# Moving the second half's patch products for the second pixel group ahead of the third group, in a vision tower on eight cores

## The chip, the cores and the metric

The kernel runs on the eight cores of one Trainium2 chip. Each core takes 8 of the 64 images and does the whole computation for them, with no exchange between cores. The metric is the time on the device in microseconds (us) of the slowest core. Before the change it is 194.11 us, the median of three runs (193.81 to 194.95).

## The reference

Each 96 x 96 image with 3 channels is cut into 6 x 6 patches of 16 x 16, which makes 36 tokens of 768 numbers. One matrix takes them to 256 numbers. Two residual layers follow:

```
h = patches @ W.T + b                                  # (64, 36, 768) -> (64, 36, 256)
h = h + attention(layernorm(h))                        # 16 heads of 16, rotary positions, softmax
h = h + experts(layernorm(h))                          # router: top 2 of 8; each expert is an attention of its own
layernorm(x) = (x - mean(x)) / sqrt(var(x) + 1e-5)     # over the 256 numbers of a token
```

The change is in the first line and in how it overlaps with the first layernorm.

## The kernel before, in words

A core holds its 288 tokens (8 images of 36) with the 256 features on the partitions, as two chunks m = 0 and 1 of 128. The tokens are treated in two halves u = 0 and 1 of 144. The 768 numbers of a patch are six blocks c of 128, and h[m, u] is the sum of six products in one PSUM bank: `patches(u, m, c)` is one matmul, 128 x 128 weights times 144 columns. Banks 0 and 1 (called proj in the trace) take the first half, banks 6 and 7 (valb) the second. `add_patches(u, m, lo, hi)` issues the products c = lo to hi - 1 and signals `patch_done` behind the sixth.

Pixels and weights come in three groups of blocks, `TOK_GROUPS = ((0, 1), (1, 3), (3, FC))` with FC = 6. The pixels are loaded by ScalarE's queue, the weights by SyncE's; the two DMAs of a group raise one semaphore, on which TensorE waits (`tok_loaded[k]`). While TensorE waits it runs `keep_warm`, matmuls on constants whose results are never read.

Behind the products of the first half a chain starts that is handed between three engines, in an order written out by hand for each of them:
- ScalarE adds the bias and writes h (`keep_patches`, L848).
- TensorE forms the mean over the features with a matmul on a constant matrix (`mean`, two matmuls at L325 into mxb), VectorE subtracts it (`center`, L921), ScalarE squares (`square`, L690).
- TensorE forms the variance, four matmuls of a single column (`variance`, L325 into scb). ScalarE takes the root (`root`, L694), VectorE the reciprocal and puts it on a diagonal (`deviation`, L932 and L926).
- TensorE spreads it over the partitions (`replicate`, L351), VectorE multiplies (`scale`, L938), and the products for queries and keys start (`rope_qk`, L325).

The second half follows behind it with the same steps; `mean(0, 1)` is issued right behind `replicate(0, 0)`. ScalarE's order in this place is: h for the two chunks of half 0, the square, h of chunk 0 of half 1, the root, h of chunk 1 of half 1, the second square.

Of the kernel before, what the change touches and what calls it, by code (L numbers as in the profile page):

```python
# [44 lines left out]
FC = CHANNELS * PATCH * PATCH // P  # L45
UNITS = 2
# [47 lines left out]
def build(nc, pixels, tokW, w_attn, wqkv, wout, table, out):  # L94
    with ExitStack() as ctx:
# [82 lines left out]
        bank = [*proj, mxb[:, 0], mxb[:, 1], scb[:, 0], scb[:, 1], *valb]  # L178
# [11 lines left out]
        TOK_GROUPS = ((0, 1), (1, 3), (3, FC))  # L190
# [128 lines left out]
        def _(pe):  # L319
# [13 lines left out]
            def mean(n, u):  # L333
                if n == 0:
                    wait(("h_ready", KC * (u + 1)))
                else:
                    wait(("out_added", u + 1))
                product(bank[NORM_BANKS[n, u][0]][:, 0:HALF], [(mean_d[:], h[:, c, half(u)]) for c in range(KC)]).then_inc(S["mean_done"], 1)

            def variance(n, u):  # L340

                wait(("squared", UNITS * n + u + 1))
                o = bank[NORM_BANKS[n, u][1]]
                for t in range(NT // 2):
                    at = u * HALF + t * RT
                    last = product(o[0:RT, t:t + 1], [(sq[:, c, at:at + RT], mean_d[:, 0:1]) for c in range(KC)])
                last.then_inc(S["var_done"], 1)
# [249 lines left out]
            def keep_warm(o, count):  # L597

                for _ in range(count):
                    mm(o[:, 0:P], mean_d[:], mean_r[:], start=True, stop=True)  # L600
# [4 lines left out]
            def patches(u, m, c):  # L605
                return mm(bank[PATCH_BANKS[u][m]][:, half(u)], tokw[:, c, chunk(m)], xpix[:, c, half(u)], start=(c == 0), stop=(c == FC - 1))  # L606

            def add_patches(u, m, lo, hi):
                for c in range(lo, hi):
                    last = patches(u, m, c)  # L610
                if hi == FC:
                    last.then_inc(S["patch_done"], 1)

            for k, (lo, hi) in enumerate(TOK_GROUPS):
                pe.wait_ge(tok_loaded[k], 32)
                for u in range(UNITS if k == 0 else 1):
                    for m in range(KC):
                        add_patches(u, m, lo, hi)
                if hi < FC:  # L620
                    keep_warm(bank[3], 5 if k == 0 else 4)
            lo, hi = TOK_GROUPS[1]
            add_patches(1, 0, lo, hi)
            mean(0, 0)
            add_patches(1, 0, hi, FC)
            add_patches(1, 1, lo, hi)
            variance(0, 0)
            add_patches(1, 1, hi, FC)

            wait(("h_ready", KC + 1))  # L630
            replicate(0, 0)
# [744 lines left out]
```

## Time and profile before

| | |
|---|---|
| median of three runs | 194.11 us (193.81 to 194.95) |
| the profiled execution | 193.71 us |
| its span, slowest core (core 5) | 191.5 us |
| spans of the eight cores | 187.5 to 191.5 us |
| mean granted TensorE clock, by core | 0.985 to 0.997 |
| TensorE busy, slowest core | 169.2 us, 88% of the span |
| ScalarE, VectorE, GpSimd busy | 115.2, 134.0 and 115.5 us |

The span of a core is the time from its first to its last instruction. A row of a timeline is a run of like instructions: start, how long from the first start to the last end, engine, line, operation, tile written and tiles read, and the count.
### The profile page before, as it was taken

To read this page: it belongs to the slowest core of one execution; us is meant where nothing else is said; L and a number is where in the kernel's file an instruction comes from. 1 tells how busy PE (TensorE), PEld (TensorE's weight loads), DVE (VectorE), ACT (ScalarE), POOL (GpSimd) and SP (SyncE) were. 2 spreads that over 40 slices of the span, in tenths; PEclk is the share of its full clock that TensorE was granted. 3 is DMA by queue.
4 is the path that set the end of the run, shared out by engine and by line. 5 is a ranking of instruction groups with operands and counts; after the bars stand their busy time and mean duration, and the time that the engine had idled before them with its cause. 6 is when DMAs were issued, how large, how long until landed. Compare 5 with 4: busy or idle time off the path is not lost.

```text
span 191.5 us, 8991 instructions; the slowest of 8 cores (187.5 to 191.5 us)
## 1 busy us (share of the span) xinstructions
PE 169.2 (88%) x3952; PEld 138.1 (72%) x3952; DVE 134.0 (70%) x302; ACT 115.2 (60%) x247; POOL 115.5 (60%) x141
## 2 busy tenths in 40 slices
PE   7869997788989999799898899899988999998980
PEld 6769875568778777577776687677866787885670
DVE  0002776656445687978975869979987788999782
ACT  3012654764796799866777679557845867652120
POOL 8200255740222227766599869999986976963831
PEclk9979999999999999999999999999999999999997
DMA  6849950000000140320200643123540002010002
GB/s 146 255 106 273 323 206 3 5 3 2 3 0 3 21 150 0 113 58 5 58 3 5 176 120 89 53 63 108 147 113 8 3 3 89 5 33 5 3 3 62
DMA packets 7061, 13.54 MB, mean 71 GB/s; under 512 B 1256, under 2 KB 2800, under 8 KB 7024
## 3 DMA queue, kind: packets, MB, share of 16 engines
q1 hardware_dynamic: 6592, 12.09, 22.1%
q10 hardware_dynamic: 432, 0.88, 1.8%
q8 instruction: 31, 0.51, 1.1%
q14 instruction: 6, 0.05, 0.1%
HBM read 12.67 MB, written 0.30 MB: 68 GB/s over the span
## 4 chain that ended last, share of the span: by engine, by line
PE 61%; DVE 13%; ACT 8%; issue 5%; DMA 5%; POOL 4%; ACTq 1%; DVEq 0%; POOLq 0%
PE proj L325 26%; PE scb L469 6%; PE valb L503 5%; DMA xpix<-in_pixels 5%; PE scb L457 4%; PE mxb L446 4%; POOL maxdiag L1283 3%; PE valb L491 3%; PE proj L397 3%; ACT VP L769 3%; DVE rowmax L974 3%; PE valb L325 2%; DVE rsum L987 2%; DVE KM L965 2%; PE valb L606 2%
## 5 line engine op out<-in xcount | busy, mean ns | idle before, releaser
L1283 POOL TENSOR_TENSOR maxdiag<-rowmax,ct 128x288 bf16<-128x288 f32 x72 | 47.9, 687 | 47.3 <-DVE rowmax L974 46.9
L974 DVE TENSOR_REDUCE rowmax<-mxb 128x8 f32<-128x288 f32 x72 | 29.5, 451 | 15.2 <-PE mxb L446 14.9
L987 DVE RECIPROCAL rsum<-valb 128x144 f32<-128x144 f32 x35 | 36.8, 1050 | 4.2 <-PE valb L491 4.0
L778 ACT ACTIVATE probs<-scb 128x576 f32<-128x576 f32 x36 | 23.5, 654 | 24.4 <-PE scb L469 24.3
L325 PE MATMUL proj<-x_hi,w_hi 128*128 128x288 f32 x84 | 27.4, 327 | 3.1 <-issue 1.4
L1274 POOL TENSOR_TENSOR w_lo<-wx,w_hi 128x512 fp32r<-128x512 f32 x21 | 26.5, 1278 | 0.0
L469 PE MATMUL scb<-QM,kf 32*36 32x72 f32 x1152 | 24.6, 222 | 0.7 <-issue 0.7
L325 PE MATMUL proj<-x_lo,w_hi 128*128 128x288 f32 x84 | 24.8, 295 | 0.0
L325 PE MATMUL proj<-x_hi,w_lo 128*128 128x288 f32 x84 | 24.6, 293 | 0.0
L965 DVE TENSOR_SCALAR KM<-kf,ct 128x288 bf16<-128x288 f32 x32 | 19.5, 649 | 4.6 <-ACT kf L716 3.7
L325 PEld LDWEIGHTS proj<-x_hi,w_hi 128*128 128x128 f32 x84 | 15.7, 187 | 8.3 <-issue 5.0
L769 ACT ACTIVATE VP<-proj 36x256 f32<-36x256 f32 x48 | 19.1, 398 | 4.0 <-PE proj L397 3.4
L469 PEld LDWEIGHTS scb<-QM,kf 32*36 32x36 f32 x1152 | 19.1, 108 | 1.7 <-issue 1.3
L457 PE MATMUL scb<-maxdiag,same_slot 128*128 128x288 bf16 x72 | 16.2, 291 | 3.5 <-POOL maxdiag L1283 2.9
L503 PE MATMUL valb<-probs,VP 128*32 128x36 f32 x1152 | 17.0, 201 | 1.5 <-ACT probs L778 0.9
L503 PEld LDWEIGHTS valb<-probs,VP 128*32 128x32 f32 x1152 | 13.0, 111 | 5.6 <-ACT probs L778 2.1
L707 ACT ACTIVATE QM<-proj,qbm,ct 128x288 f32<-128x288 f32 (+1 forms) x32 | 16.6, 575 | 0.0
L491 PE MATMUL valb<-probs,ct 128*32 128x144 f32 x280 | 16.4, 294 | 0.0
L325 PEld LDWEIGHTS proj<-x_lo,w_hi 128*128 128x128 f32 x84 | 15.8, 188 | 0.1
L325 PEld LDWEIGHTS proj<-x_hi,w_lo 128*128 128x128 f32 x84 | 15.8, 188 | 0.0
L446 PEld LDWEIGHTS mxb<-KM,QB 32*64 32x64 bf16 x576 | 7.8, 104 | 9.2 <-issue 8.5
L705 ACT ACTIVATE QB<-proj,ct 128x288 bf16<-128x288 f32 (+1 forms) x16 | 7.8, 487 | 10.3 <-PE proj L325 10.3
(167 smaller groups left out, 318.6 us busy)
## 6 DMA issues: line engine op xcount, KB each, us to landing
wx<-in_wqkv SPq DMA_DIRECT2D x15, 256.0 KB, 2.8
wx<-in_wqkv SPq DMA_DIRECT2D x3, 768.0 KB, 11.7
wo<-in_wout SPq DMA_DIRECT2D x8, 256.0 KB, 3.9
gate_all<-gate_dram SPq DMA_DIRECT2D x8, 144.0 KB, 3.8
w<-in_w_attn SPq DMA_DIRECT2D x2, 512.0 KB, 7.3
xpix<-in_pixels ACTq DMA_DIRECT2D x1, 432.0 KB, 9.4
tokw<-in_tok_W SPq DMA_DIRECT2D x1, 384.0 KB, 7.3
ct<-in_table SPq DMA_DIRECT2D x1, 375.0 KB, 9.2
```

What stands on the lines that cost most here:

```text
L325: last = mm(o, lhsT, rhs, start=(k == 0), stop=(k == len(pairs) - 1))
L457: mm(scb[:, c, 0:NH * T], same_slot[:], maxdiag[:, k % 2, c].rearrange("p h t -> p (h t)"), start=True, stop=False)
L469: last = mm(pair_columns(scb[positions(j), c, 0:NH * T])[:, g, i], kf[at, s % 2, g, image(n)], QM[at, s % 2, g, :, image(n)], start=False, ...
L491: last = mm(o[tile(x, g), HT:2 * HT].rearrange("p (c i t) -> p c i t", c=KC, i=2), const("ones_slot"), probs[:, k % 2].rearrange("k c (g x ...
L503: last = mm(o[tile(x, g), image(2 * c + i)], VP[:, s % 2, 2 * p + i, g * HH + 2 * c + x].rearrange("k d j -> k (d j)"), probs[:, k % 2, c, ...
L769: last = act_f(dst, src, ACT.Copy)
L778: act_f(probs[:, k % 2].rearrange("p c h t -> p c (h t)"), scb[:, :, 0:NH * T], ACT.Exp, scale=HD ** -0.5)\
L965: last = v.tensor_scalar(KM[:, s % 2, chunks, x, tokens], kf[:, s % 2, chunks, tokens], xmask[:, x:x + 1], None, ALU.mult)
L974: v.tensor_reduce(rowmax[:, k % 2, c], mxb[:, c, 0:NH * T].rearrange("p (h t) -> p h t", t=T), AX, ALU.max)\
L987: v.reciprocal(rsum[:, k % 2], (bank[2] if at_end else valb[k % 2])[:, HT:2 * HT]).then_inc(S["rsum_ready"], 1)
L1274: g_.tensor_tensor(w_lo[:, t], wx[:, (s - 1) % WQ, t], w_hi[:, t], ALU.subtract).then_inc(S["w_lo_ready"], 1)
L1283: g_.tensor_tensor(maxdiag[:, k % 2, c], rowmax[:, k % 2, c].unsqueeze(2).to_broadcast([P, NH, T]), const("negdiag").unsqueeze(1).to_broad ...
```

## The change

Before, TensorE took both halves of the first pixel group when it came, but of the second and the third group only the first half; behind the second group it ran four keep-warm matmuls. The second half's products of these two groups stood behind, between the steps of the first half's layernorm. Now both halves of the second group are taken as soon as it has come, which is four products on real data where the four keep-warm matmuls stood. The second half's products of the third group remain behind, three before `mean(0, 0)` and three between it and `variance(0, 0)`. The name `lo, hi` keeps the bounds of the last group out of the loop. No load, no wait and no other engine's code is changed.

```diff
             for k, (lo, hi) in enumerate(TOK_GROUPS):
                 pe.wait_ge(tok_loaded[k], 32)
-                for u in range(UNITS if k == 0 else 1):
+                for u in range(UNITS if hi < FC else 1):
                     for m in range(KC):
                         add_patches(u, m, lo, hi)
-                if hi < FC:
-                    keep_warm(bank[3], 5 if k == 0 else 4)
-            lo, hi = TOK_GROUPS[1]
+                if k == 0:
+                    keep_warm(bank[3], 5)
             add_patches(1, 0, lo, hi)
             mean(0, 0)
-            add_patches(1, 0, hi, FC)
             add_patches(1, 1, lo, hi)
             variance(0, 0)
-            add_patches(1, 1, hi, FC)
```

TensorE's instructions around the wait for the third group, before and now, with the semaphores that a row waits on (L600 is `keep_warm`, L606 `patches`, proj the first half, valb the second):

```order
 L606 MATMUL proj<-xpix,tokw 128x144 [waits tok_loaded1]
 L606 MATMUL proj<-xpix,tokw 128x144 x3
-L600 MATMUL mxb<-mean_r,mean_d 128x128 x4
+L606 MATMUL valb<-xpix,tokw 128x144 x4
 L606 MATMUL proj<-xpix,tokw 128x144 [waits tok_loaded2]
 L606 MATMUL proj<-xpix,tokw 128x144 x5
-L606 MATMUL valb<-xpix,tokw 128x144 x2
+L606 MATMUL valb<-xpix,tokw 128x144 x3
```

Four products of the second half went ahead of the wait for the third group. Between the first half's last product and the mean there are three instead of two.

The rows that follow on TensorE, from the first half's mean (L325 into mxb) over its variance (into scb) and its replicate (L351) to the second half's mean, before:

```order
L325 MATMUL mxb<-h,mean_d 128x144
L606 MATMUL valb<-xpix,tokw 128x144 x5
L325 MATMUL scb<-mean_d,sq 72x1 [waits squared]
L325 MATMUL scb<-mean_d,sq 72x1 x3
L606 MATMUL valb<-xpix,tokw 128x144 x3
L351 MATMUL valb<-rdiag,ones 128x144 [waits diag_ready,h_ready]
L325 MATMUL mxb<-h,mean_d 128x144 [waits h_ready]
```

and now:

```order
L325 MATMUL mxb<-h,mean_d 128x144
L606 MATMUL valb<-xpix,tokw 128x144 x3
L325 MATMUL scb<-mean_d,sq 72x1 [waits squared]
L325 MATMUL scb<-mean_d,sq 72x1 x3
L351 MATMUL valb<-rdiag,ones 128x144 [waits diag_ready,h_ready]
L325 MATMUL mxb<-h,mean_d 128x144 [waits h_ready]
```

Of the eight products that stood behind the mean, three are left, all ahead of the variance. Nothing stands between the variance and the replicate.

## Rows read from the trace of the kernel before

**Rows 1.** The page: its first line, and a line of its DMA issues.
```profile
span 191.5 us, 8991 instructions; the slowest of 8 cores (187.5 to 191.5 us)
...
w<-in_w_attn SPq DMA_DIRECT2D x2, 512.0 KB, 7.3
```

**Rows 2.** Timeline of TensorE, core 0: start, length, engine, line, what, count.
```profile
11.04 1.74 PE L606 MATMUL proj<-xpix,tokw 128*128 128x144 f32 x12 [1.42 <-DMA xpix<-in_pixels]
12.61 0.65 PE L606 MATMUL valb<-xpix,tokw 128*128 128x144 f32 x4
13.25 0.76 PE L325 MATMUL mxb<-h,mean_d 128*128 128x144 f32 x4
13.84 1.39 PE L606 MATMUL valb<-xpix,tokw 128*128 128x144 f32 x10
15.07 0.64 PE L325 MATMUL scb<-mean_d,sq 128*72 128x1 f32 x8
15.57 0.98 PE L606 MATMUL valb<-xpix,tokw 128*128 128x144 f32 x6
16.68 0.48 PE L351 MATMUL valb<-rdiag,ones 72*128 72x144 f32 x2
17.02 0.76 PE L325 MATMUL mxb<-h,mean_d 128*128 128x144 f32 x4
...
17.83 1.15 PE L325 MATMUL mxb<-xn,w 128*128 128x144 f32 x8
```

**Rows 3.** Timeline of ScalarE, core 0, the same stretch.
```profile
12.81 0.38 ACT L848 ACTIVATE h<-proj,ct 128x144 f32<-128x144 f32 x1 [0.29 <-PE proj L606]
14.53 0.44 ACT L690 ACTIVATE sq<-xn 128x288 f32<-128x288 f32 x1 [1.33 <-DVE xn L921]
...
15.74 0.26 ACT L694 ACTIVATE std<-scb,ct 72x2 f32<-72x2 f32 x1 [0.50 <-PE scb L325]
16.59 0.38 ACT L848 ACTIVATE h<-valb,ct 128x144 f32<-128x144 f32 x1 [0.58 <-PE valb L606]
```

**Rows 4.** Timeline of TensorE, core 5.
```profile
8.12 1.05 PE L600 MATMUL mxb<-mean_r,mean_d 128*128 128x128 f32 x8
11.13 2.61 PE L606 MATMUL proj<-xpix,tokw 128*128 128x144 f32 x12 [1.95 <-DMA xpix<-in_pixels]
13.53 1.16 PE L606 MATMUL valb<-xpix,tokw 128*128 128x144 f32 x4
14.49 1.03 PE L325 MATMUL mxb<-h,mean_d 128*128 128x144 f32 x4
...
16.58 0.64 PE L325 MATMUL scb<-mean_d,sq 128*72 128x1 f32 x8
```

**Rows 5.** The list of cores: span and mean granted clock.
```profile
core 3: 190.4 us, clock 0.989
...
core 5: 191.5 us, clock 0.985
```

**Rows 6.** Timeline of TensorE, core 7, the third group's first products.
```profile
10.62 1.74 PE L606 MATMUL proj<-xpix,tokw 128*128 128x144 f32 x12 [1.74 <-DMA xpix<-in_pixels]
```

**Rows 7.** Timeline of VectorE, core 0, scaling of the first half.
```profile
17.20 0.46 DVE L938 TENSOR_TENSOR xn<-xn,valb 128x288 f32<-128x288 f32 x1 [0.67 <-PE valb L351]
```

**Rows 8.** Busy time by stretch, core 0: stretch, length, then each engine's busy us.
```profile
14.60:17.00 2.40, 2.27 (x22) 2.02 (x20) 0.47 (x2) 1.28 (x4) 0.00 (x0) 1.00 1.05 389
```

**Rows 9.** Busy time by stretch, core 2.
```profile
26.00:29.00 3.00, 1.53 (x51) 0.84 (x50) 2.46 (x7) 2.31 (x6) 2.61 (x4) 1.00 0.03 11
```

**Rows 10.** Timeline of TensorE, core 2, from the second pair's scores.
```profile
29.30 1.19 PE L469 MATMUL scb<-QM,kf 32*36 32x72 f32 x32
...
50.62 0.41 PE L457 MATMUL scb<-maxdiag,same_slot 128*128 128x288 bf16 x2
```

**Rows 11.** The same two rows of core 4.
```profile
29.34 0.71 PE L469 MATMUL scb<-QM,kf 32*36 32x72 f32 x32
...
49.48 0.41 PE L457 MATMUL scb<-maxdiag,same_slot 128*128 128x288 bf16 x2
```

## The prediction

> **What bounds the kernel now.** I read four views: the page's first line for the slowest core, the list of cores, the timelines of the first 25 us, and the clock column of the stretches. The program ends with its slowest core: 191.5 us, while another core ends at 187.5 [rows 1]. The profiled execution took 193.71 us, so 2.2 us lie around the span; the median of the three timed runs is 194.11, 0.4 above. I work out spans and add 2.6 for the number that is compared.
>
> The change lies in the first 20 us of each core. In the pattern of core 0 [rows 2], TensorE waits for the third part of the pixels and starts on it at 11.04. What follows is a chain through three engines. I count in passes, as the trace does: each fp32 matmul is two. Ten passes of a patch product go from 13.84 to 15.07, 0.123 us each. The twelve for the first half end their issue at 12.61. Then come four passes of the second half, and at 13.25 the mean of the first half. That is not TensorE's limit: ScalarE writes the last half-chunk of h from 12.81 to 13.19 [rows 3], and four passes from 12.61 are issued by 13.10. VectorE centres, ScalarE squares until 14.97 (14.53 + 0.44), the variance starts at 15.07, ScalarE takes the root at 15.74, VectorE builds the diagonal, and the replicate starts at 16.68. The patch passes of the second half fill the holes of that chain. Core 5, the slowest, runs the same pattern slower: its passes between 13.53 and 14.49 take 0.24 each instead of 0.123 [rows 4], and its mean granted clock is 0.985 [rows 5]. TensorE there was at the lower of its two levels, 1.2 GHz, for a stretch after having waited 1.95 us for pixels. From the first pass on the third part to the variance core 5 needs 5.45 us (11.13 to 16.58), core 0 4.03: 1.42 us lost.
>
> **Ahead of the wait.** The four keep-warm matmuls are eight passes and last 1.05 us (core 5, 8.12 to 9.17) [rows 4]. Eight real passes of 144 columns last at most 8 x 0.123 + 0.16, some 1.15 us, the 0.16 being what a pass lasts beyond its issue (the four from 12.61 last 0.65 = 4 x 0.123 + 0.16). TensorE then still waits 1.85 us for the pixels in core 5 and 1.64 in core 7, whose wait is 1.74 now [rows 4, 6]. The added work costs nothing; without that cover (pixels already there) it would cost 0.1.
>
> **Between the pixels and the mean.** On the path nothing leaves: the four passes that were taken out of this place stood beside ScalarE's write. Now all six of the remaining passes for chunk 0 stand there, so the mean can be issued at 12.61 + 6 x 0.123 = 13.35, 0.10 later than 13.25. But today it stops for h: its four passes take 0.59 (13.25 to 13.84) where four unstopped take 0.49. Its last pass then comes at the same time, 13.84 - 0.12. Centre, square and variance stay: **0.00 us**. At the lower level (core 5) the six passes take 6 x 0.24 and the mean starts at 14.97 instead of 14.49; part of its passes then fall behind the clock's return at about 15.2, so that the variance is later by about 0.2. Bounds for this step: 0 and +0.48.
>
> **Between the mean and the replicate.** Ten passes stood between mean and variance, now six; six stood behind the variance, now none. The variance waits for the squares (14.97) and the replicate for the diagonal (16.68), so neither comes earlier. TensorE idles instead: from 14.58 (13.84 + 6 x 0.123) to 15.02 and from 15.57 to 16.68, apart from tails. Cost on the chain 0.00; a first pass behind a wait is up to 0.10 dearer, as the mean shows, so I keep 0 to +0.1.
>
> **Behind the replicate** there is one gain. The second half's mean waits at 17.02 for h of chunk 1, which ScalarE can start only when the last six passes are through: 16.59, until 16.97 [rows 3]. In the changed kernel the patches are ready before the root; ScalarE does this write at 16.00 and is done at 16.38. The mean then follows the replicate: 16.68 + 0.20 (its two passes last 0.48, one alone 0.12 + 0.16) + 0.12 = 17.00, and without a stop it takes 0.49 instead of 0.59. VectorE is free at 17.66 (17.20 + 0.46) [rows 7], just in time for it. The rope product, now 0.81 behind the mean's start, then comes 0.71 behind 17.00, at 17.71 instead of 17.83: **-0.12 us**. This is next held by the scaling on VectorE, which lets no more go. The sum of the chain is 0.00 + 0.00 - 0.12 = -0.12 us, between -0.12 and +0.2. Everything behind is unchanged and starts so much sooner.
>
> **What the sum leaves out is the clock.** From 14.6 to 17.0 core 0 has TensorE busy for 2.27 of 2.40 us [rows 8]. After the change there remain the tail of the last patch pass (0.16), the variance (0.64, passes of one column each) and the replicate with the start of the mean (0.33): some 1.1 of 2.4. How the clock takes such a stretch is to be seen in the same trace. In core 2 TensorE is busy 1.53 of 3.00 us from 26 to 29 [rows 9], its work in small pieces between waits, and at 29.30 its 32 score passes last 1.19 us, against 0.71 for the same passes in core 4, which starts them at 29.34 [rows 10, 11]. So the clock fell without one long wait, on one core and not on the other. Core 2 reaches the same later block at 50.62, core 4 at 49.48: price 50.62 - 29.30 - (49.48 - 29.34) = 1.18 us. In the stretch behind the new hole TensorE sets much of the chain (mean, four products of rope and values), so I take from 1.18 to 1.42 us, the two measured prices; as the work there is as dense as in core 5, I take 1.3. Bounds: 0 (clock stays) and 1.42. The Trainium skill ("TensorE: Matmul & The Clock Gate", section "A second HAM failure mode: psum-queue depth-cycling") says that short idle times between groups of matmuls, if frequent, are enough for the clock to swing between its levels. By that rule the new holes are paid for on every core that meets them, by the measured word of core 2 only on some. It is the rule that speaks against this change.
>
> Only the slowest core counts. Core 5 at 191.5 already holds one such loss; core 3, with none in its front, ends at 190.4 [rows 5]. One loss on a core like core 3 gives 190.4 - 0.12 + 1.3 = 191.6, which is today's span. The loss gets commoner, but the maximum over eight cores moves little until two fall on the same core.
>
> **The rivals.**
> 1. *One loss on the slowest core, as now, more often* (forecast). 191.6 to 191.7 + 2.6 = 194.3 us. For: rows 8 to 11. Against: one-column passes may count as work for the clock. Chance 0.42.
> 2. *Nothing but the chain*: the passes fill a wait, but no end of a chain stood on them, and the change does not do what it says. 194.11 - 0.12 = 194.0 us. For: the writes of h, squares and diagonal are the last to arrive at each place. Chance 0.25.
> 3. *The first loss goes and none comes.* The wait in core 5 shrinks from 1.95 to 1.85 us or less, towards core 7's 1.74, at which the clock stayed at 2.4 GHz (its twelve passes last 1.74 us against 2.61 [rows 4, 6]). Core 5 would end 1.42 earlier, or somewhat less, as the rope weights land 7.3 us after an issue near 11.2 [rows 1]; core 3 becomes the last: 190.4 - 0.12 + 2.6 = 192.9 us. Against: the new hole comes with it. Chance 0.08.
> 4. *Slower: two losses on one core.* The place is the hole between variance and replicate, 15.57 to 16.68; the clock falls behind it on a core that also falls at the pixel wait or near 29. Core 5: 191.5 + 0.1 + 1.2 to 1.3 = 192.9; core 3 with the new loss and core 2's: 190.3 + 1.3 + 1.18 = 192.8. Plus 2.6: 195.4 us. It decides once about half of the cores fall in the new stretch, for then a core with two is nearly always among eight. Chance 0.25.
>
> **How the numbers follow.** The forecast is that of the likeliest, 194.3 us. About what a measurement of this kernel can tell from no change is 0.5%, 1.0 us: faster is under 193.1, slower over 195.1. Rivals 1 and 2 lie between (0.67), rival 3 is faster (0.08), rival 4 slower (0.25). The range goes from rival 3's 192.9 to just over rival 4's 195.4: 193.0 to 195.6; some of either tail is left outside. The likeliest case alone has 193.8 to 194.8.
>
> **What would show it.** Right if in an undisturbed core the mean's first pass comes 2.3 us behind the first on the third part, the variance at 4.0 as today, TensorE idle about 0.4 and 1.1 us around it, ScalarE's last write of h right behind the root, and the rope product 0.12 earlier relative to those pixels. The clock column says the rest: cores that fall between 17 and 19 us are rival 1 or 4, and two stretches in the slowest core are rival 4. I am wrong on the mechanism if the variance comes clearly earlier or later in an undisturbed core, and on the clock if no core falls there and the time still rises, or if it falls in all eight.

## The result: half a per cent slower, and the profile after

The changed kernel takes 195.34 us (median of 22 runs, 194.23 to 198.74); the kernel before, run beside it as often, 194.24. The ratio is 1.0048, with a 95% interval of 1.0027 to 1.0070. Repeated in a later experiment it is 1.0034 (1.0000 to 1.0068). So it is slower, by about 0.9 us. The medians take in all runs; the ratios leave out those in which one die or both ran visibly slower, whatever the kernel. The profiled execution took 195.58 us; its page, the first line and the row of TensorE's clock in 40 slices:

```profile
span 193.3 us, 8975 instructions; the slowest of 8 cores (187.6 to 193.3 us)
...
PEclk9997897999999999999999999999999999999997
```

The slowest core (core 7) has two dents in the clock, at slices 4 and 5 (14 to 24 us) and at slice 7 (29 to 34). The list of cores:

```profile
core 0: 191.1 us, clock 0.981
...
core 4: 187.6 us, clock 0.993
...
core 6: 191.3 us, clock 0.975
core 7: 193.3 us, clock 0.977
```

An undisturbed core first, core 4, in which the clock stayed up over all of this stretch. This is its timeline of TensorE, the stretch that rows 2 show of core 0 before (start, length, engine, line, what, count, idle time before with its releaser):

```profile
8.83 1.14 PE L606 MATMUL valb<-xpix,tokw 128*128 128x144 f32 x8
10.33 1.74 PE L606 MATMUL proj<-xpix,tokw 128*128 128x144 f32 x12 [0.35 <-DMA xpix<-in_pixels]
11.90 0.90 PE L606 MATMUL valb<-xpix,tokw 128*128 128x144 f32 x6
12.64 0.66 PE L325 MATMUL mxb<-h,mean_d 128*128 128x144 f32 x4
13.13 0.90 PE L606 MATMUL valb<-xpix,tokw 128*128 128x144 f32 x6
14.32 0.68 PE L325 MATMUL scb<-mean_d,sq 128*72 128x1 f32 x8 [0.29 <-ACT sq L687]
15.97 0.48 PE L351 MATMUL valb<-rdiag,ones 72*128 72x144 f32 x2 [0.97 <-DVE rdiag L923]
16.29 0.66 PE L325 MATMUL mxb<-h,mean_d 128*128 128x144 f32 x4
16.78 0.38 PE L600 MATMUL valb<-mean_r,mean_d 128*128 128x128 f32 x2
17.00 1.25 PE L325 MATMUL mxb<-xn,w 128*128 128x144 f32 x8
18.09 0.62 PE L325 MATMUL scb<-mean_d,sq 128*72 128x1 f32 x8
```

From the first pass on the third pixel group to the replicate it takes 15.97 - 10.33 = 5.64 us, and so it did in [rows 2] (16.68 - 11.04). The chain through the engines did not move. Two holes opened in TensorE, of 0.29 and 0.97 us, the first ended by the squares and the second by the diagonal.

Then a core in which the clock fell. Core 7 by stretch; behind the stretch and its length come the busy us of TensorE and the other engines, and the last but two is the granted clock:

```profile
14.60:17.00 2.40, 1.14 (x12) 0.91 (x11) 0.46 (x2) 1.21 (x4) 0.00 (x0) 1.00 1.00 236
17.50:20.00 2.50, 2.50 (x12) 2.50 (x12) 0.65 (x2) 0.44 (x1) 0.00 (x0) 0.50 1.03 347
31.00:34.00 3.00, 2.83 (x90) 2.07 (x90) 1.10 (x3) 0.65 (x1) 0.45 (x2) 0.50 0.02 5
```

TensorE is busy for 1.14 of 2.40 us, where core 0 had 2.27 before [rows 8], and right behind it the clock is at 0.50, 1.2 GHz. At 31 us it falls again. Cores 0, 1, 3 and 5 fell there too, between 29 and 34 us, without having fallen behind the hole; with core 7 that is five cores, where the kernel before had two (2 and 6). No run here tells whether the change causes these falls too. In core 6 it fell once behind the hole and stayed low:

```profile
18.00:20.00 2.00, 2.00 (x11) 2.00 (x10) 0.28 (x1) 0.44 (x1) 0.00 (x0) 0.50 0.96 270
20.00:22.00 2.00, 2.00 (x14) 2.00 (x13) 1.60 (x6) 0.97 (x2) 0.44 (x1) 0.50 0.97 309
22.00:24.50 2.50, 2.50 (x12) 2.50 (x12) 1.36 (x5) 1.96 (x5) 0.46 (x1) 0.50 0.99 294
```

What that costs is read from the third group's first pass to the first `maxdiag` matmul of the attention (L457). Its start in cores 4, 7 and 6, one row each, and core 7's first pass on the third group:

```profile
25.68 0.30 PE L457 MATMUL scb<-maxdiag,same_slot 128*128 128x288 bf16 x1
...
11.08 1.74 PE L606 MATMUL proj<-xpix,tokw 128*128 128x144 f32 x12 [0.68 <-DMA xpix<-in_pixels]
...
27.98 0.30 PE L457 MATMUL scb<-maxdiag,same_slot 128*128 128x288 bf16 x1
...
11.17 1.74 PE L606 MATMUL proj<-xpix,tokw 128*128 128x144 f32 x12 [0.95 <-DMA xpix<-in_pixels]
...
29.13 0.30 PE L457 MATMUL scb<-maxdiag,same_slot 128*128 128x288 bf16 x1
```

(The rows with 11.17 and 29.13 are core 6's.) Core 4: 25.68 - 10.33 = 15.35 us. Core 7: 27.98 - 11.08 = 16.90, so one low stretch costs 1.55. Core 6: 29.13 - 11.17 = 17.96, so the long one costs 2.61. Core 0 before, undisturbed, needed 15.41 (26.45 - 11.04):

```profile
26.45 0.30 PE L457 MATMUL scb<-maxdiag,same_slot 128*128 128x288 bf16 x1
```

The change thus gained 0.06 us in a core where the clock holds, and lost 1.55 to 2.61 us in 2 of 8 cores.

These losses are in the front. The end of core 7 has another part. Its matmul (L457) at 107.56 us, and the same one of core 5, the slowest of the kernel before; then, in core 7, the one row in which the two part:

```profile
107.56 0.42 PE L457 MATMUL scb<-maxdiag,same_slot 128*128 128x288 bf16 x2
...
114.44 0.26 PE L446 MATMUL mxb<-KM,QB 32*64 32x72 bf16 x7 [2.20 <-issue]
...
107.75 0.42 PE L457 MATMUL scb<-maxdiag,same_slot 128*128 128x288 bf16 x2
```

(107.75 is core 5's before.) Up to there the slowest cores of the two profiled executions are level, for core 5 before had lost 1.42 us at its pixel wait. Core 7 then stands for 2.20 us amid 16 like matmuls, waiting for nothing that the profile shows, with the clock at 1.00. That its span is 193.3 us, against 191.5 for core 5 before, comes from this stop and not from the clock. One pair of profiles therefore can't show why the median rose. The granted clocks of all runs can: they are on record for each core. In the 19 compared runs of the change the slowest core had a mean clock of 0.974, in the repetition 0.973, and in the kernel before, run beside the later experiments, 0.984 to 0.985. As the clock has two levels, that is an estimate of 10 us at the lower one in the slowest core (2 x 0.026 x 193) against 6 us before.

### The profile page after: what moved, and what is told of

It reads as the page before. It is cut to its first block, busy times and chain, and to the rows that moved or that the text cites. A ratio compares the mean times of both kernels' runs of the same rounds, so it can differ in the third digit from the quotient of the medians.

```text
span 193.3 us, 8975 instructions; the slowest of 8 cores (187.6 to 193.3 us)
## 1 busy us (share of the span) xinstructions
PE 170.1 (88%) x3944; PEld 139.0 (72%) x3944; DVE 134.0 (69%) x302; ACT 114.6 (59%) x247; POOL 115.6 (60%) x141
## 4 chain that ended last, share of the span: by engine, by line
PE 57%; DVE 17%; ACT 8%; issue 6%; DMA 5%; POOL 4%; ACTq 1%; DVEq 0%; POOLq 0%
PE proj L325 24%; PE scb L469 6%; PE valb L503 5%; DMA xpix<-in_pixels 5%; PE scb L457 4%; ACT VP L766 3%; PE valb L491 3%; DVE KM L962 3%; PE mxb L446 3%; DVE rsum L984 3%; PE proj L397 3%; DVE rowmax L971 3%; POOL maxdiag L1280 2%; PE mxb L325 2%; DVE VP L977 1%
## 5 line engine op out<-in xcount | busy, mean ns | idle before, releaser
L325 PE MATMUL proj<-x_hi,w_hi 128*128 128x288 f32 x84 | 27.4, 326 | 1.9 <-ACT sq L793 0.5
L469 PE MATMUL scb<-QM,kf 32*36 32x72 f32 x1152 | 25.1, 225 | 0.0
L325 PE MATMUL proj<-x_lo,w_hi 128*128 128x288 f32 x84 | 24.8, 295 | 0.0
L325 PE MATMUL proj<-x_hi,w_lo 128*128 128x288 f32 x84 | 24.7, 293 | 0.0
L962 DVE TENSOR_SCALAR KM<-kf,ct 128x288 bf16<-128x288 f32 x32 | 19.5, 649 | 4.6 <-ACT kf L713 3.7
L766 ACT ACTIVATE VP<-proj 36x256 f32<-36x256 f32 x48 | 19.1, 397 | 4.9 <-PE proj L397 4.3
L325 PEld LDWEIGHTS proj<-x_hi,w_hi 128*128 128x128 f32 x84 | 15.7, 187 | 6.9 <-issue 3.4
L469 PEld LDWEIGHTS scb<-QM,kf 32*36 32x36 f32 x1152 | 19.6, 110 | 1.2 <-issue 1.0
L457 PE MATMUL scb<-maxdiag,same_slot 128*128 128x288 bf16 x72 | 16.3, 293 | 3.6 <-POOL maxdiag L1280 2.2
L503 PE MATMUL valb<-probs,VP 128*32 128x36 f32 x1152 | 17.6, 203 | 1.7 <-issue 1.5
L325 PEld LDWEIGHTS proj<-x_lo,w_hi 128*128 128x128 f32 x84 | 15.8, 188 | 0.1
L325 PEld LDWEIGHTS proj<-x_hi,w_lo 128*128 128x128 f32 x84 | 15.8, 188 | 0.0
L446 PE MATMUL mxb<-KM,QB 32*64 32x72 bf16 x576 | 12.0, 199 | 4.1 <-issue 4.1
```

The costliest lines, as they stand in the source:

```text
L325: last = mm(o, lhsT, rhs, start=(k == 0), stop=(k == len(pairs) - 1))
L446: last = mm(pair_columns(mxb[slot(j), c, 0:NH * T])[:, g, i], QB[at, s % 2, g, n], KM[at, s % 2, g, :, image(n)], start=True, stop=True)
L457: mm(scb[:, c, 0:NH * T], same_slot[:], maxdiag[:, k % 2, c].rearrange("p h t -> p (h t)"), start=True, stop=False)
L469: last = mm(pair_columns(scb[positions(j), c, 0:NH * T])[:, g, i], kf[at, s % 2, g, image(n)], QM[at, s % 2, g, :, image(n)], start=False, ...
L503: last = mm(o[tile(x, g), image(2 * c + i)], VP[:, s % 2, 2 * p + i, g * HH + 2 * c + x].rearrange("k d j -> k (d j)"), probs[:, k % 2, c, ...
L766: last = act_f(dst, src, ACT.Copy)
```

## The experiments

Theory one: the two holes let TensorE's clock fall behind them on some cores, and with eight cores the slowest pays for it. Theory two: the loss is in the new order of the products, or ahead of the wait for pixels, and what the clock does is chance. All ratios below are to the kernel before, run on the same chip in the same experiment. The mean granted clock is the mean over all cores of the compared runs. It was 0.982 for the change when it was first measured, and 0.990 for the kernel before, run beside the first experiments; clocks of the kernel before beside the change's first runs are not on record.

**The holes filled, the order kept.**

```diff
             add_patches(1, 1, lo, hi)
+            keep_warm(bank[3], 2)
             variance(0, 0)
+            keep_warm(bank[3], 3)
```

> The changed kernel with constant matmuls (results unused) in the two holes that it opened: two between the first half's last patch product and its variance, three between the variance and the replicate. Theory one (the holes let TensorE's clock fall behind 17 us): no core falls between 16 and 19 us, and the time goes back to that of the kernel before or a little under it, ratio to before 0.995 to 1.001. Theory two (the loss sits in the new order of the products or ahead of the pixel wait, not in the holes): the ratio stays at 1.003 to 1.007. In an undisturbed core both expect the rope product some 6.7 us behind the first pass on the third pixel group.

Ratio 1.0014 (0.9986 to 1.0043), mean granted clock 0.989. No core fell between 11 and 29 us. Core 1 of its profile, timeline and stretch:

```profile
14.69 0.68 PE L325 MATMUL scb<-mean_d,sq 128*72 128x1 f32 x8
15.23 0.91 PE L600 MATMUL mxb<-mean_r,mean_d 128*128 128x128 f32 x6
16.34 0.48 PE L351 MATMUL valb<-rdiag,ones 72*128 72x144 f32 x2 [0.20 <-DVE rdiag L925]
...
26.05 0.30 PE L457 MATMUL scb<-maxdiag,same_slot 128*128 128x288 bf16 x1
```

```profile
14.60:17.00 2.40, 2.20 (x22) 2.01 (x21) 0.60 (x3) 0.83 (x4) 0.00 (x0) 1.00 0.90 262
```

Third group to attention is 26.05 - 10.70 = 15.35 us, as in core 4 of the change; the other cores of this profile show 15.35 or 15.36 too. The order is that of the change, and work without a result stands where a result was computed before. The ratio lies just above what theory one had (up to 1.001) and below what theory two had (from 1.003). Its interval does not tell this kernel from the one before, and overlaps with the change's; what speaks for theory one more clearly is the clock, 0.989 against 0.982, and in the slowest core 0.985 against 0.974.

**The holes alone, without the move.**

```diff
-            lo, hi = TOK_GROUPS[1]
             add_patches(1, 0, lo, hi)
             mean(0, 0)
-            add_patches(1, 0, hi, FC)
             add_patches(1, 1, lo, hi)
             variance(0, 0)
-            add_patches(1, 1, hi, FC)
```

> The kernel before, with its four keep-warm matmuls kept and with the second half's products of the second pixel group left out altogether (so this part of the computation is missing), the rest in the changed kernel's order: the holes alone, without the move. Theory one (holes): 2 or more of the 8 cores fall between 16 and 19 us, ratio to before 1.003 to 1.008, as for the change. Theory two (the move itself): ratio 0.998 to 1.002, as the holes alone cost nothing on the chain.

Ratio 1.0065 (1.0039 to 1.0092), mean granted clock 0.981. From 17.5 to 19.5 us the eight cores of its profile, in order:

```profile
17.50:19.50 2.00, 2.00 (x21) 2.00 (x21) 1.15 (x5) 0.74 (x3) 0.00 (x0) 1.00 1.03 316
...
17.50:19.50 2.00, 2.00 (x13) 1.97 (x13) 0.91 (x2) 0.44 (x1) 0.00 (x0) 0.72 0.98 272
...
17.50:19.50 2.00, 2.00 (x22) 1.97 (x21) 1.11 (x3) 0.44 (x1) 0.00 (x0) 1.00 0.94 259
...
17.50:19.50 2.00, 2.00 (x11) 2.00 (x10) 0.88 (x2) 0.44 (x1) 0.00 (x0) 0.50 0.89 230
...
17.50:19.50 2.00, 2.00 (x11) 2.00 (x11) 0.26 (x1) 0.44 (x1) 0.00 (x0) 0.50 0.97 266
...
17.50:19.50 2.00, 2.00 (x14) 2.00 (x13) 1.17 (x5) 0.31 (x2) 0.00 (x0) 0.50 0.93 248
...
17.50:19.50 2.00, 2.00 (x11) 1.98 (x10) 0.51 (x2) 0.44 (x1) 0.00 (x0) 0.57 0.98 284
...
17.50:19.50 2.00, 2.00 (x10) 2.00 (x10) 0.45 (x1) 0.44 (x1) 0.00 (x0) 0.50 1.01 316
```

Six of eight fell, none of them behind a wait for a DMA in this stretch. The slowest core's clock over the compared runs is 0.974, as in the change. This kernel leaves out the second half's products of the second group, so it does less work than the kernel before, and the same keep-warm matmuls stand ahead of its pixels; it is still slower by 1.3 us (0.65% of 193.3). So the holes alone, without the move and without its real passes ahead of the wait, cost at least what the change costs. Together with the filled kernel it is shown that the emptied stretch is the cause.

**The known thin place at 28 us, filled in the kernel before.** Both kernels' clocks fall at about 30 us on some cores [rows 9, 10].

```diff
-attend(0, {3: ...}, {1: [lambda: turn_v(0, 1)]})
+attend(0, {3: ...}, {0: [lambda: wait(("rope_a_made", 4)), lambda: keep_warm(bank[7], 4)], 1: [lambda: turn_v(0, 1)]})
```

> The kernel before plus four constant matmuls behind the first scores of the first attention, in the wait of about 0.9 us at 28 us, where the clock fell on 2 cores of the kernel before and on 5 of the changed one at about 30 us. Theory one (thin stretches cost by the clock wherever they are): fewer cores fall near 30 us and the time goes down by 0.3 to 1.0 us, ratio 0.995 to 0.999. Theory two (these falls don't set the slowest core): 0.999 to 1.002. If the added matmuls stand in the way of the next step: over 1.002.

Ratio 1.0009 (0.9975 to 1.0042), mean granted clock 0.992 against 0.990. No core of its profile fell near 30 us, but no gain can be told; one of up to 0.25% is not excluded. The mean clock is as high as in the versions with both fillings below.

**Both fillings on the changed kernel**, run three times.

> The changed kernel with both fillings, in the two new holes and at 28 us. Theory one: no core falls ahead of 27 us, few near 30, ratio to before 0.993 to 0.998, the best of the four. Theory two: as the change, 1.003 to 1.007.

> The changed kernel with both fillings (new holes and 28 us) once more, to narrow its interval. By the clock theory 0.995 to 0.998, faster than both kernels; if its first result was chance, 0.999 to 1.002.

> The changed kernel with both fillings a third time, beside the unmodified change on the same chip. By the clock theory 0.995 to 0.999 of the kernel before, and 0.7 to 1.5 us below the change; if the two earlier results were chance, 1.000 to 1.003.

Ratios 0.9976 (0.9945 to 1.0006), 0.9972 (0.9931 to 1.0013) and 0.9965 (0.9939 to 0.9991). Each alone is weak, but they agree, and the third excludes no change: some 0.3% or 0.6 us under the kernel before. In the third set the kernel takes 193.06 us and the change itself 194.22. It is the only version that beats both kernels. Its mean clock is 0.992 against 0.989 for the kernel before there. But the clock alone does not explain the gain: the kernel before with the late filling has a mean clock of 0.992 too, and a ratio of 1.0009. Why the two fillings pay on the changed kernel, where neither shows a gain by itself, stays open.

**The change itself, once more.**

> The changed kernel itself on the chip and beside the kernel before that the others are compared with: ratio 1.003 to 1.007 as at first, mean granted clock over all cores near 0.982 against 0.990.

Ratio 1.0034 (1.0000 to 1.0068), clock 0.984 against 0.989. In the profile three cores fell right behind the hole (1, 3 and 4), two of them for the long stretch, as core 3 in the first row here. A fourth, core 5, fell at 19 us, also for the long stretch, behind the hole and one more wait of 0.85 us, for the weights of the rope product (second row). It fell again at 32 us and is the slowest core of this profile, at 191.8 us:

```profile
19.00:25.00 6.00, 6.00 (x30) 6.00 (x30) 3.15 (x11) 3.17 (x7) 1.20 (x2) 0.50 0.96 293
...
18.52 1.79 PE L325 MATMUL mxb<-xn,w 128*128 128x144 f32 x8 [0.85 <-DMA w<-in_w_attn]
```

**Which hole?** Three constant matmuls behind the variance only; two between mean and variance only; and, without any added work, the last three products moved from between mean and variance to behind the variance:

> The changed kernel with three constant matmuls in the hole behind the variance only (15.6 to 16.7 us); the hole between mean and variance stays. If the long hole behind the variance is what lets the clock fall: no or one core falls between 16 and 19 us, ratio to before 0.998 to 1.002. If both holes are needed filled: still 2 or more cores, 1.003 or more.

> The changed kernel with two constant matmuls in the short hole between mean and variance only. If the hole behind the variance decides, the falls stay, but fewer than in the change, as the stretch is a little denser: ratio 1.002 to 1.005. If this hole is the one that matters: 0.999 to 1.002.

> The changed kernel with its last three patch products moved from between mean and variance to behind the variance; no work added. The hole between mean and variance grows to about 1.2 us, the one behind the variance shrinks to about 0.3. The total of work between the pixels and 17 us is that of the change, so by the clock theory (what counts is how full the whole stretch is) the ratio stays at 1.003 to 1.006, with 2 or more cores falling between 16 and 19 us; if only the place of the hole ahead of the replicate counts, 0.998 to 1.001.

```diff
             mean(0, 0)
-            add_patches(1, 1, lo, hi)
             variance(0, 0)
+            add_patches(1, 1, lo, hi)
```

Filling behind the variance: 1.0002 (0.9970 to 1.0035), clock 0.989, no core fell between 16 and 19 us. Filling between: 0.9986 (0.9953 to 1.0018), clock 0.989, and two cores fell (6 at 18.6 and 0 at 19.1 us), both for the long stretch. Both had stood still for the rope weights behind the unfilled hole, for 1.02 us in core 6 and 0.75 in core 0. Core 6's row:

```profile
18.82 1.54 PE L325 MATMUL mxb<-xn,w 128*128 128x144 f32 x5 [1.02 <-DMA w<-in_w_attn]
```

With the hole behind the variance filled, core 3 waited 1.05 us for the same weights and did not fall. I had expected 1.002 to 1.005 for the filling between and was wrong on the time: either filling brings it back to where I can't tell it from the kernel before. The moved products: 1.0014 (0.9974 to 1.0053), clock 0.986, and three cores fell at 16.4 to 17.5 us. The timeline of core 0 shows that the hole only changed its place:

```profile
12.68 0.66 PE L325 MATMUL mxb<-h,mean_d 128*128 128x144 f32 x4
14.36 0.68 PE L325 MATMUL scb<-mean_d,sq 128*72 128x1 f32 x8 [1.02 <-ACT sq L687]
14.90 0.98 PE L606 MATMUL valb<-xpix,tokw 128*128 128x144 f32 x6
```

So it seems to be the amount of work in the whole stretch, not the place of one hole, but the ratio is the same 1.0014 as with both holes filled. It lies between the two expectations, and its interval holds both 0.998 and 1.005; only the falls and the mean clock (0.986, between the change and the filled versions) speak for it. That part stays open.

**The keep-warm matmuls back as well**, behind the eight real passes and ahead of the pixels.

```diff
-                if k == 0:
-                    keep_warm(bank[3], 5)
+                if hi < FC:
+                    keep_warm(bank[3], 5 if k == 0 else 4)
```

> The changed kernel with both fillings and the four keep-warm matmuls back as well, behind the eight real passes and ahead of the pixel wait, where the clock fell on 1 core before and on 2 in a profile of the version with both fillings. Theory one: no falls between 11 and 16 us, ratio 0.993 to 0.998. But where the pixels have come, the eight passes stand in the way, by up to 0.9 us: if that is more common than a long wait, the ratio is 0.998 to 1.003.

Ratio 1.0080 (1.0051 to 1.0108): the slowest of all, and outside both expectations. The front is not to blame. The third group starts at 10.3 to 11.3 us in all cores and the attention follows 15.2 to 16.0 us later. The loss is at 106 to 110 us; core 0's timeline there:

```profile
106.19 0.45 PE L491 MATMUL valb<-probs,ct 128*32 128x144 f32 x6
109.60 0.64 PE L491 MATMUL valb<-probs,ct 128*32 128x144 f32 x2 [2.96 <-issue]
```

TensorE stands for 2.96 us amid one group of eight matmuls, waiting for nothing that the profile shows. Behind the stop the clock fell, in cores 0, 1 and 3. Such stops at about 105 to 125 us occur in all kernels of this study, the one before included, on some cores (1.79 us in core 3 before, 2.20 in core 7 of the change); here six cores had one of 1.86 to 2.96 us. That the eight extra passes moved something that makes TensorE's instructions arrive late is only a guess. It was not tried.

## Why the range held and the forecast was low

Range and chances held the result: 195.34 lies in 193.0 to 195.6. The forecast number, 194.3, was 1.0 us low, and the likeliest case, 193.8 to 194.8, was not the one that came. By the prediction's own line (slower over 195.1) the result is its outcome "slower", which had a chance of 0.25.

*Ahead of the wait*: right in the cost of the passes, too high in the cover. Eight real passes last 1.14 us (predicted 1.15). Of the wait for pixels, forecast at 1.64 and 1.85 us in cores 7 and 5, 0.68 is left in core 7 and nothing in core 5, where the last passes end as the third group starts. The moment at which the pixels and weights land differs from one execution to the next by more than this step's cost.

*Between the pixels and the mean*: right. The mean starts 12.64 - 10.33 = 2.31 us behind the first pass (2.3 predicted), four passes take 0.49, and the variance starts at 3.99 us against 4.03.

*Holes*: right in place and in size: 0.29 and 0.97 us where 0.44 and 1.11 were worked out without the tails of the passes, and 1.14 of 2.40 us busy where 1.1 was.

*Behind the replicate*: the mechanism was right as far as the rope product, and a cost behind it was left out. ScalarE does write h right behind the root; core 4's timelines of ScalarE and VectorE:

```profile
15.03 0.26 ACT L691 ACTIVATE std<-scb,ct 72x2 f32<-72x2 f32 x1 [0.50 <-PE scb L325]
15.19 0.37 ACT L845 ACTIVATE h<-valb,ct 128x144 f32<-128x144 f32 x1
...
17.47 0.44 ACT L687 ACTIVATE sq<-xn 128x288 f32<-128x288 f32 x1 [1.91 <-DVE xn L918]
```

```profile
16.49 0.46 DVE L935 TENSOR_TENSOR xn<-xn,valb 128x288 f32<-128x288 f32 x1 [0.67 <-PE valb L351]
16.98 0.46 DVE L918 TENSOR_TENSOR xn<-h,mxb 128x288 f32<-128x288 f32 x1
```

The rope product comes 6.67 us behind the third group instead of 6.79, the predicted 0.12. But it now starts with the end of the scaling, at 16.95, and what follows a wait is slower: its eight passes are followed by the variance 1.09 us later (17.00 to 18.09), against 0.99 in core 0 before (17.83 to 18.82). The weight loads of these passes, first in core 0 before and then in core 4 now:

```profile
17.72 1.04 PEld L325 LDWEIGHTS mxb<-xn,w 128*128 128x128 f32 x8
...
17.00 1.03 PEld L325 LDWEIGHTS mxb<-xn,w 128*128 128x128 f32 x8
```

Before, the first load starts 0.11 us ahead of the first pass; now both start at 17.00. The Trainium skill says that TensorE loads the next weights while the present matmul runs ("TensorE: Matmul & The Clock Gate", section "Step-by-step: what each phase is for"). The trace agrees for passes without a stop, as 17.72 against 17.83 shows, and behind a wait this lead is missing: 0.59 against 0.49 us for the mean, 1.09 against 0.99 here. I had used this at the mean, and forgotten it at the rope product. Net gain to the attention: 0.06 us, not 0.12.

*The clock* is where the prediction failed. Its step was: "The loss gets commoner, but the maximum over eight cores moves little until two fall on the same core." The frequency was too small, and so the forecast stayed with one loss: in the two profiles of the change 2 and 4 of 8 cores fell at 17 to 19 us, with the holes alone 6 of 8, and more cores than before fell at about 30 us. With so many, two losses on one core are common: in both profiles of the change the slowest core had them. The price was off as well. Taken as 1.3 us, it is 1.55 for one low stretch behind the hole, and it was not foreseen that the clock, once down here, may stay down until about 25 us, for 2.61. The second loss, at 31 us in core 7, was priced at 1.18 and cost 1.0: from 27.98 to the same matmul at 52.52 it takes 24.54 us, and 23.55 in core 4 (25.68 to 49.23).

Rival 4, two losses on one core with the time 195.4, had a chance of 0.25 and is the mechanism that came, but the closeness of its number is in part luck. Core 7's span of 193.3 us, against 192.8 to 192.9 worked out, holds the stop of 2.20 us at 112 to 114 us, which no rival had. The sum of rival 4 itself starts from core 3's 190.4 us, and core 3 before had such a stop of 1.79 us, which the prediction did not see. The median of 195.34 us, 1.1 us above the kernel before in its own set (0.9 by the ratio), lies near rival 4's number. Rivals 2 and 3 did not come: the chain alone would have given no loss, and the slowest cores have more time at the lower clock, not less. One half of rival 3 did: no core of the two profiles of the change fell at the pixel wait, as core 5 had before.

The rule that was weighed against the change, in the Trainium skill ("TensorE: Matmul & The Clock Gate", section "A second HAM failure mode: psum-queue depth-cycling"), pointed the right way. By that rule, the trace agrees: holes of 0.29 and 0.97 us, with no long wait, can be enough. That only some cores pay, 6 of 8 at most, is what the prediction had from core 2.

## What to carry to other kernels

Work that fills a wait is not idle because its result could be had elsewhere: before moving it ahead, read what remains of TensorE in the stretch it leaves, and if that is about half empty, try constant matmuls there. The busy share of TensorE by stretch, core by core, shows such places; the list of granted clocks over all cores shows this loss more clearly than the median does (0.982 and 0.984 against 0.990 and 0.989), as the time is a maximum over cores and hides it. It does not show every loss: the slowest version of all, at 1.0080, had a mean clock of 0.989. Before the slowest core's end is put down to a cause, its timeline has to be read to the end: here a stop at 112 us would have passed for the price of the clock. And a new wait on TensorE cost about 0.10 us more than the wait itself at the two places where it was read.

## What the runs showed of the hardware that was not expected

The clock can stay at 1.2 GHz through work without a gap: core 3 in the repetition of the change was busy for 6.00 of 6.00 us from 19 to 25 us with the clock at 0.50 throughout. From the third group to the attention that core takes 18.03 us, 2.68 more than an undisturbed one's 15.35. And TensorE stopped for 2.96 us within a group of eight independent matmuls with nothing to wait for in the profile; such stops come and go from core to core and from kernel to kernel, and one of them can outweigh an edit of this size. What causes them stays open.
